# The last expert stage of a one-core model: 160 slots per top-1 expert, filled and emptied by matmuls

**Trace summary.** One profiled execution on the slowest core, in us unless ns is written; L12 is line 12 of the kernel. 1 busy time (PEld: TensorE's weight loads), 2 busy tenths in 40 slices (PEclk: granted clock), 3 DMA queues, 4 the chain that ended last, 5 costly groups with the idle time before them and its releaser, 6 DMA issues. The chain is left out here.

```text
span 4885.5 us, 88755 instructions
## 1 busy us (share of the span) xinstructions
PE 4191.7 (86%) x25541; PEld 2673.7 (55%) x25541; DVE 3488.4 (71%) x17559; ACT 2252.5 (46%) x7305; POOL 396.2 (8%) x322
## 2 busy tenths in 40 slices
PE   8999999999999998758888888888862479699879
PEld 6888888888888886523333333333331245232556
DVE  7888888888888886647677777777644569444435
ACT  4555555555555554326455555555532112233213
POOL 0000000000000000111111111111100100133100
PEclk9999999999999998869888888888875579799979
DMA  0000000000000000121222222222200001000001
GB/s 28 2 2 2 2 2 2 2 2 2 2 2 2 2 2 10 45 64 26 47 51 47 51 47 51 47 51 47 48 16 8 0 23 32 24 10 7 18 5 34
DMA packets 81174, 105.27 MB, mean 22 GB/s; under 512 B 25967, under 2 KB 74282, under 8 KB 78763
## 3 DMA queue, kind: packets, MB, share of 16 engines
q1 hardware_dynamic: 80747, 100.28, 8.5%
HBM read 69.17 MB, written 30.26 MB: 20 GB/s over the span
## 5 line engine op out<-in xcount | busy, mean ns | idle before, releaser
L287 DVE CUSTOM_DVE_ANT_0 I-219junk<-I-215encw,I-218expo,I-227rec 128x77 f32<-128x77 f32 x3072 | 941.5, 356 | 5.5
L1315 DVE TENSOR_REDUCE I-41383nmax<-ps 128x1 f32<-128x512 f32 x768 | 501.4, 684 | 225.8 <-PE ps L984 218.9
L1203 ACT ACTIVATE I-41386prob<-ps 128x512 f32<-128x512 f32 x768 | 428.6, 596 | 234.7 <-PE ps L1021 232.0
L265 ACT ACTIVATE I-217tanh_s<-ps 128x77 f32<-128x77 f32 x1024 | 241.3, 236 | 595.0 <-PE ps L245 595.0
L245 PEld LDWEIGHTS ps<-I-212hist,I-49small 128*128 128x128 f32 x2048 | 304.9, 188 | 296.9 <-DVE I-212hist L323 296.8
L245 PE MATMUL ps<-I-212hist,I-49small 128*128 128x77 f32 x2048 | 456.5, 304 | 0.1
L251 PE MATMUL ps<-I-217tanh_s,I-49small 128*128 128x77 f32 x2048 | 454.6, 304 | 0.0
L984 PE MATMUL ps<-I-41377kS,I-41376qS 96*128 96x512 bf16 x768 | 333.4, 460 | 127.2 <-DVE I-41383nmax L1315 57.7
L247 PE MATMUL ps<-I-212hist,I-216uh_h 128*128 128x128 f32 x2048 | 439.9, 296 | 0.0
L252 PE MATMUL ps<-I-212hist,I-49small 128*128 128x128 f32 x2048 | 439.8, 296 | 0.0
L273 ACT ACTIVATE I-223hh<-I-229gate_t,I-228pre,I-222rh 128x1 f32<-128x1 f32 x1024 | 395.4, 386 | 84.6
(11 more groups left out here) (511 smaller groups left out, 7463.1 us busy)
## 6 DMA issues: line engine op xcount, KB each, us to landing
I-41376qS<-parts SPq DMA_DIRECT2D x24, 768.0 KB, 7.5
parts<-I-41395room SPq DMA_DIRECT2D x36, 384.0 KB, 2.5
parts<-I-41395room SPq DMA_DIRECT2D x36, 256.0 KB, 2.2
I-41377kS<-parts SPq DMA_DIRECT2D x12, 768.0 KB, 8.0
parts<-I-41395room SPq DMA_DIRECT2D x36, 128.0 KB, 1.8
I-49small<-in_layers SPq DMA_DIRECT2D x6, 768.0 KB, 8.9
I-41376qS<-I-41385mrow SPq DMA_DIRECT2D x192, 2.0 KB
I-41376qS<-I-41392crow SPq DMA_DIRECT2D x192, 2.0 KB
```

Source lines behind the costliest of these rows:

```text
L287: return e.tensor_tensor_reduce(junk[:, 2 * g + b, :], encw[:, g, b, :], expo[:, b, :], inv[:, b:b + 1], rec[:, b, g:g + 1], ALU.mult, ALU ...
L1203: e.activation(prob[:, tau % 2, j, :], k.ps[:, b, :], ACT.Exp, scale=scale).then_inc(free[b], 1)
L1315: e.tensor_reduce(nmax[:, U % HG, i, j:j + 1], k.ps[:, use[0], :], AX.X, ALU.max, negate=True).then_inc(free[use[0]], 1)
```

**Starting point.**

- time, median of 3 runs: 4880.37 us (4876.05 to 4881.4)
- the profiled execution's own time: 4887.3 us
- its span: 4885.5 us
- TensorE (PE) busy: 4191.7 us, 86%
- VectorE (DVE) busy: 3488.4 us, 71%
- ScalarE (ACT) busy: 2252.5 us, 46%
- first matmul of the last router: 4730.90 us
- first matmul of the last experts: 4763.28 us
- store of the output issued: 4881.13 us

**Reference program.**

```python
x = h.reshape(T, Dh)                       # T = 1024, Dh = 128, E = 8, F_FF = 512
logits = x @ gate_w.T + gate_b
probs = jax.nn.softmax(logits, axis=-1)
idx = jnp.argmax(probs, axis=-1)
top_prob = jnp.max(probs, axis=-1)
one_hot = jax.nn.one_hot(idx, E, dtype=jnp.int32)
pos = jnp.take_along_axis(jnp.cumsum(one_hot, axis=0), idx[:, None], axis=1)[:, 0] - 1
keep = pos < capacity                      # capacity = 160
safe_pos = jnp.where(keep, pos, 0)
buf = jnp.zeros((E, capacity, Dh), dtype=x.dtype)
buf = buf.at[idx, safe_pos].add(x * keep[:, None].astype(x.dtype))
hdn = jax.nn.relu(jnp.einsum('ecd,edf->ecf', buf, w1) + b1[:, None, :])
eout = jnp.einsum('ecf,efd->ecd', hdn, w2) + b2[:, None, :]
gathered = eout[idx, safe_pos]
out = gathered * (top_prob * keep.astype(x.dtype))[:, None]
```

**Change tried.** A new function `top1_experts` replaces the router, the spreading stage, the experts and the store of the last layer, in one block. Each expert has 160 slots. VectorE builds zeros and ones that say which token lies in which slot (`to_slot`, tokens on the partitions) and the same the other way about (`to_token`, slots on the partitions). Matmuls with `to_slot` gather each expert's tokens into 160 columns; the two layers of that expert run on these columns; the outputs are turned in tiles of 128 slots; and matmuls with `to_token` bring all slots back to the tokens, summed in PSUM. One VectorE operation per tile multiplies by the top probability and adds to the stream, and the output is stored in two halves. All weights of the eight experts are loaded at the block's start.

```diff
--- before.py
+++ after.py
@@ -2534,6 +2534,234 @@
 
 
 
+SLOTS = 160
+NSLOT = 8 * SLOTS // P
+
+
+def top1_experts(nc, k, nT, tokens, acc, wr, bias, blocks, b2x, out):
+
+
+    E = 8
+    GROUP = 2 * SLOTS
+    with ExitStack() as ctx:
+        w = sbuf(ctx, nc, "w", [P, E, 4, 257])
+        to_slot = sbuf(ctx, nc, "to_slot", [P, NT, E * SLOTS])
+        to_token = sbuf(ctx, nc, "to_token", [P, NSLOT, B * T])
+        number = sbuf(ctx, nc, "number", [P, E * SLOTS])
+        place_row = sbuf(ctx, nc, "place_row", [P, B * T])
+        picked = [sbuf(ctx, nc, f"picked{u}", [P, SLOTS]) for u in range(2)]
+        hid = [sbuf(ctx, nc, f"hid{u}", [P, 4, SLOTS]) for u in range(2)]
+        outT = sbuf(ctx, nc, "outT", [P, E * SLOTS])
+        outs = sbuf(ctx, nc, "outs", [P, NSLOT, D])
+        tri_b, ones_b = (sbuf(ctx, nc, n, [P, P], BF16) for n in ("tri_b", "ones_b"))
+        lg, eq, low, kept, place = (sbuf(ctx, nc, n, [P, NT, E]) for n in ("lg", "eq", "low", "kept", "place"))
+        mask = sbuf(ctx, nc, "mask", [P, NT, E], BF16)
+        most, first, total, top, slot = (sbuf(ctx, nc, n, [P, NT]) for n in ("most", "first", "total", "top", "slot"))
+        rank, base, b2 = (sbuf(ctx, nc, n, [P, E]) for n in ("rank", "base", "b2"))
+        row1 = sbuf(ctx, nc, "row1", [P, 1])
+        numbers_of = sbuf(ctx, nc, "numbers_of", [P, NSLOT])
+        over = lambda v: v[:].unsqueeze(2).to_broadcast([P, NT, E])
+        each = lambda v: v.unsqueeze(1).to_broadcast([P, NT, E])
+        in_bank = lambda b: k.ps[:, b, 0:NT * E].rearrange("p (i w) -> p i w", w=E)
+        scores, before, const = in_bank(0), in_bank(1), k.ps[:, 4, :]
+        row_ps = k.ps[:, 2:4, :].rearrange("p b n -> p (b n)")
+        sum_of = lambda i: k.ps[:, 6 + i // TPB, (i % TPB) * P:(i % TPB + 1) * P]
+        full = [(SLOTS * (e + 1)) // P for e in range(E)]
+        tiles_of = [range(full[e - 1] if e else 0, full[e]) for e in range(E)]
+        names = ("consts bf logits masked counts lowered exps slots rows place_row step to_slot to_token gathered picked "
+                 "up hid down outT turned outs summed added stored ")
+        with stage(nc, names + " ".join(f"load{n}" for n in range(E))) as (block, s):
+            load = [s.load0, s.load1, s.load2, s.load3, s.load4, s.load5, s.load6, s.load7]
+
+            @block.sync
+            def _(e):
+                for n in range(E):
+                    e.dma_start(w[:, n], blocks[4 * n:4 * n + 4].rearrange("c p n -> p c n")).then_inc(load[n], 16)
+                rows = out.rearrange("(i p) d -> p i d", p=P)
+                for b in range(B):
+                    e.wait_ge(s.added, TPB * (b + 1))
+                    e.dma_start(rows[:, TPB * b:TPB * (b + 1), :], acc[:, TPB * b:TPB * (b + 1), :]).then_inc(s.stored, 16)
+                e.wait_ge(s.stored, 16 * B)
+
+            @block.tensor
+            def _(e):
+                for i in range(NT):
+                    mm = e.matmul(scores[:, i, :], nT[:, i * P:(i + 1) * P], wr, start=(i == 0), stop=True,
+                                  skip_group_check=True)
+                mm.then_inc(s.logits, 1)
+                e.matmul(const[:, 0:P], k.ones, k.tri, start=True, stop=True, skip_group_check=True)
+                e.matmul(const[:, P:P + 1], k.tri, k.ones[:, 0:1], start=False, stop=True, skip_group_check=True)
+                e.matmul(const[:, 2 * P:2 * P + E], b2x, k.ident[0:4 * E, 0:4 * E:4], start=False, stop=True,
+                         skip_group_check=True).then_inc(s.consts, 1)
+                e.wait_ge(s.masked, 1)
+                e.wait_ge(s.bf, 2)
+                e.matmul(before[:, :, :], tri_b[:], mask[:], start=True, stop=False, skip_group_check=True)
+                for j in range(NT - 1):
+                    mm = e.matmul(before[:, j + 1:, :], ones_b[:], mask[:, j:j + 1, :].to_broadcast([P, NT - 1 - j, E]),
+                                  start=False, stop=(j == NT - 2), skip_group_check=True)
+                mm.then_inc(s.counts, 1)
+                e.wait_ge(s.slots, 1)
+                for i in range(NT):
+                    mm = e.matmul(row_ps[:, i * P:(i + 1) * P], slot[:, i:i + 1].to_broadcast([P, P]), k.ident,
+                                  start=(i % TPB == 0), stop=True, skip_group_check=True)
+                mm.then_inc(s.rows, 1)
+
+                def gather(n):
+                    if n % 2 == 0:
+                        e.wait_ge(s.to_slot, NT * (n // 2 + 1))
+                    if n >= 2:
+                        e.wait_ge(s.picked, n - 1)
+                    for i in range(NT):
+                        mm = e.matmul(k.ps[:, n % 2, 0:SLOTS], tokens[:, i, :], to_slot[:, i, n * SLOTS:(n + 1) * SLOTS],
+                                      start=(i == 0), stop=(i == NT - 1))
+                    mm.then_inc(s.gathered, 1)
+
+                def up(n):
+                    e.wait_ge(s.picked, n + 1)
+                    e.wait_ge(load[n], 16)
+                    if n == 0:
+                        e.wait_ge(s.place_row, 2)
+                    for c in range(4):
+                        if n and c % 2 == 0:
+                            e.wait_ge(s.hid, 4 * (n - 1) + c + 2)
+                        mm = e.matmul(k.ps[:, 2 + c // 2, (c % 2) * SLOTS:(c % 2 + 1) * SLOTS], w[:, n, c, 0:P], picked[n % 2][:],
+                                      start=True, stop=True, skip_group_check=True)
+                        if c % 2:
+                            mm.then_inc(s.up, 1)
+
+                def down(n):
+                    e.wait_ge(s.hid, 4 * n + 4)
+                    if n:
+                        e.wait_ge(s.outT, n)
+                    for c in range(4):
+                        mm = e.matmul(k.ps[:, 4, 0:SLOTS], w[:, n, c, P:2 * P], hid[n % 2][:, c, :],
+                                      start=(c == 0), stop=(c == 3))
+                    mm.then_inc(s.down, 1)
+
+                def turn(n):
+                    e.wait_ge(s.outT, n + 1)
+                    if n:
+                        e.wait_ge(s.outs, n)
+                    for j in tiles_of[n]:
+                        mm = e.transpose(k.ps[:, 5, (j - tiles_of[n][0]) * P:(j - tiles_of[n][0] + 1) * P],
+                                         outT[:, j * P:(j + 1) * P], k.ident)
+                    mm.then_inc(s.turned, 1)
+
+                def back(n):
+                    e.wait_ge(s.outs, n + 1)
+                    e.wait_ge(s.to_token, tiles_of[n][-1] + 1)
+                    for i in range(NT):
+                        for j in tiles_of[n]:
+                            mm = e.matmul(sum_of(i), to_token[:, j, i * P:(i + 1) * P], outs[:, j, :],
+                                          start=(j == 0 and i % TPB == 0), stop=(j == NSLOT - 1), skip_group_check=True)
+                        if n == E - 1 and i % TPB == TPB - 1:
+                            mm.then_inc(s.summed, 1)
+
+                gather(0)
+                for n in range(E + 3):
+                    if n + 1 < E:
+                        gather(n + 1)
+                    if n < E:
+                        up(n)
+                    if 1 <= n < E + 1:
+                        down(n - 1)
+                    if 2 <= n < E + 2:
+                        turn(n - 2)
+                    if n >= 3:
+                        back(n - 3)
+
+            @block.scalar
+            def _(e):
+                e.activation(tri_b[:], k.tri, ACT.Copy).then_inc(s.bf, 1)
+                e.activation(ones_b[:], k.ones, ACT.Copy).then_inc(s.bf, 1)
+                e.wait_ge(s.lowered, 1)
+                e.activation(eq[:], low[:], ACT.Exp).then_inc(s.exps, 1)
+                e.wait_ge(s.rows, 1)
+                for b in range(B):
+                    e.activation(place_row[:, b * T:(b + 1) * T], k.ps[:, 2 + b, :], ACT.Copy).then_inc(s.place_row, 1)
+
+                def pick(n):
+                    e.wait_ge(s.gathered, n + 1)
+                    if n >= 2:
+                        e.wait_ge(s.up, 2 * n - 2)
+                    e.activation(picked[n % 2][:], k.ps[:, n % 2, 0:SLOTS], ACT.Copy).then_inc(s.picked, 1)
+
+                pick(0)
+                for n in range(E + 2):
+                    if n + 1 < E:
+                        pick(n + 1)
+                    if n < E:
+                        for c in range(4):
+                            if c % 2 == 0:
+                                e.wait_ge(s.up, 2 * n + c // 2 + 1)
+                            if n >= 2 and c == 0:
+                                e.wait_ge(s.down, n - 1)
+                            e.activation(hid[n % 2][:, c, :], k.ps[:, 2 + c // 2, (c % 2) * SLOTS:(c % 2 + 1) * SLOTS], ACT.Relu,
+                                         bias=w[:, n, c, 256:257]).then_inc(s.hid, 1)
+                    if 1 <= n < E + 1:
+                        e.wait_ge(s.down, n)
+                        e.activation(outT[:, (n - 1) * SLOTS:n * SLOTS], k.ps[:, 4, 0:SLOTS], ACT.Identity,
```

(77 more changed lines are left out.)

**Forecast.** Only the last 155 us change, bounded by the router's counting matmuls, then TensorE in the experts. Saving 17 us at the head and 55 us in the experts, less 1 us, makes 71 us: 4809 us, range 4795 to 4832.

**After the run.** The kernel now needs 1.7% less time.

The kernel after takes 4795.4 us (median of 4 runs, 4793.56 to 4799.9) against 4878.21 us before (4 runs): a ratio of 0.9832, 95% interval 0.9815 to 0.9849, or 82.8 us less. The forecast was 4809 us and 71 us less.

The account below looks back on a forecast made before the run.

Parts of the forecast that it names:

- The main cause: Last layer's experts: TensorE never rests for 116.6 us because every token goes through all 32 chunks; forecast 61 us instead.
- The counting: Last router: 72 passes of 8 columns hold TensorE 15.53 us at half clock; 8 wide bf16 matmuls count instead.
- the allowance on the expert part: New expert part: 4 us for beginning at half clock and 4 us for waits, added to 53 us of TensorE work.
- The head: Logits to first gather: 15.5 us from the same logits, some 15 small VectorE operations and eight masks; 17 us saved.
- 7.1: Tail from VectorE's end through the store: about 5.7 us as before plus 1.4 us for the last half's additions.
- The way to a slower kernel: Experts: clock 0.50 throughout doubles the 53 us, masks or weights stall TensorE 40 us more; about 4890 us, chance 0.02.

**Why the prediction was right, and where its sum was off.**

**The main cause was named.** The old loop took all 1,024 tokens through 32 chunks at TensorE's pace. Count the columns of all passes: a chunk has two matmuls of 512 columns and eight of 128, each shown as two passes, which is 4,096, and 32 chunks have 131,072. The new block has 128 matmuls of 160 columns and 80 of 128, again two passes each, and ten transposes of 128 columns in one pass: 62,720. At full clock a pass cost 0.84 to 0.87 ns per column in both kernels (four of 512 in 1.72 us, sixteen of 160 in 2.17 us, sixteen of 128 in 1.79 us), and TensorE had no idle time in the new expert part. That part fell from 116.6 to 55.8 us, 60.8 of the 80.5 us that the changed stretch lost, and the whole kernel from 4878.21 to 4795.4 us. The 68,352 columns fewer, at these rates, are worth 57 to 60 us of the 60.8; most of the rest is half clock, which cost the old loop 2.5 us (its first eight passes of 512 took 5.94 us instead of 3.44) and the new one 0.7. Issuing every gather twice lengthened the stretch by 16.8 us, and leaving out seven eighths of the gathers shortened it by 14.5 us, close to the 17.4 and 15.2 us that the matmuls alone would give. In the old loop VectorE waited 47.2 us for TensorE, and cutting its additions to 16 features left the kernel at 4877.23 against 4877.48 us, so it was not VectorE that the old loop waited for.

**The experts proper shrank far more than the time.** Their two layers fell from 131,072 to 20,480 columns. Gathering and returning by matmuls with zeros and ones cost 40,960 columns, twice the layers: in the new block the movement is the larger expense.

**The counting was sized right.** The forecast let the counting's 15.5 us vanish nearly whole from TensorE's path. With only the counting changed in the old kernel, that kernel lost 15.0 us, and the first expert matmul came 17.3 instead of 32.4 us after the router's first.

**The term of the sum that was most off is the allowance on the expert part**, forecast as 53 us of matmuls plus 4 us for half clock and 4 us for waits. The matmuls were right: 54.6 us measured with everything in it, 53.9 without the half clock. The waits of TensorE were zero. Half clock cost 0.7 us; the 4 us were more than the 2.5 us that the old loop itself had lost to it. It was so little because the row matmuls that stand directly ahead of the gathers were what ran at the low level, and the granted clock rose about 1.3 us after the first gather:

```profile
4730.00:4731.00 1.00, 1.00 (x7) 1.00 (x6) 1.00 (x5) 0.05 (x1) 0.00 (x0) 0.50 1.05 331
4731.00:4732.00 1.00, 1.00 (x5) 1.00 (x5) 1.00 (x5) 1.00 (x2) 0.00 (x0) 0.50 0.15 46
4732.00:4733.00 1.00, 1.00 (x8) 1.00 (x8) 1.00 (x4) 0.04 (x1) 0.00 (x0) 0.96 0.01 4
4733.00:4734.00 1.00, 1.00 (x10) 1.00 (x9) 1.00 (x5) 0.24 (x1) 0.00 (x0) 1.00 0.00 0
```

In these windows of the new kernel the third figure from the end is the granted clock: 0.50, the 1.2 GHz level, until 4732 us, then 2.4 GHz. The 0.7 us belong to this execution: with every gather issued twice, after the same code, half clock cost the gathers 0.15 us.

**The head was 2.4 us too long**, 15.5 us forecast and 13.1 measured, and it came this close by luck. The terms that the forecast named add up to 11.0 us: the logits, 3.6, some 15 VectorE operations of 0.25 us, 3.8, and eight masks of 0.46 us, 3.7. The other 4.5 us of its 15.5 have no source. In the trace the logits took 3.6 us; VectorE then needed 26 operations and 5.9 us until the slot numbers were ready, ten of them (2.06 us) for a table of numbers that the sum did not name; and 3.6 us passed in the 16 passes that lay the slot numbers out as a row, which it left out. The masks, which it put in series, ran beside these passes and were done earlier, since each took 0.30 us (32 in 9.56 us). The 0.46 us came from an operation with two tensor inputs, 1.23 us for 1,024 elements; the comparison has one tensor and a scalar, and ten of 1,024 elements took 6.71 us. The Trainium skill, "VectorE: DVE Perf Modes", section "Mode 2×_2P — use both read ports for one tensor", states that a float32 operation with one tensor source in SBUF runs at twice the rate and one with two tensors does not; the trace agrees, 0.67 against 1.23 us.

**What makes up the miss of 13.6 us.** The changed stretch was forecast at 83.6 us (15.5, 61 and 7.1) and took 74.1 (13.1, 54.6 and 6.4): 9.5 us. The median before moved down by 2.2 us with its fourth run. The remaining 1.9 us lie ahead of the changed code and within the scatter of its runs, 6.3 us among the four of the kernel after. The time fell almost on the low end of the range, 4795 us, and two of the four runs lay below it. All three parts were forecast too long, so nothing cancelled between them: the mechanism was right and the margins were too wide on one side.

**The way to a slower kernel did not open.** It needed half clock throughout and VectorE or the weights holding TensorE up. The clock was full from 4732 us, VectorE had 14.0 us of work in the 54.6, and the weights had been moved by 4732 us, as the transfer rate falls from 331 through 46 to 4 GB/s.

**What to carry to other kernels.**

Where a loop's chain of waits is one engine without a gap, add up the columns of that engine's passes before and after at the rate of the trace, and add an allowance for waits only where the chain shows one: here the count alone was within 2 us and the allowances made the largest part of the miss. Count columns only for wide passes: 128 was the narrowest width at which the count held, and the old counting's passes of 8 columns cost almost as much as passes of 128. Gathering by matmuls with zeros and ones pays when it takes fewer columns than it removes; with eight experts it took twice those of the experts' layers and still halved the time. A counting step made of many narrow float32 matmuls can be had for almost nothing as a few wide bf16 ones, since the operands are only zeros and ones, which bf16 holds exactly. Width and type were changed together here; by an estimate from the 0.216 us of one narrow pass, eight wide float32 matmuls (16 passes) would have taken 3.5 us of the old 15.5, so most of the gain would come from the smaller number of passes.

**What the runs showed of the hardware that was not expected.**

- A VectorE multiply-add from PSUM hardly gets shorter with fewer elements: in the old loop an operation took 0.264 us for 128 per partition and 0.234 us for 16. What sets this floor the runs do not show.
- A float32 pass of 8 columns cost almost as much as one of 128. At the 1.2 GHz level the old counting's 72 passes of 8 columns took 15.53 us, 0.216 us each, and the new block's 16 row passes of 128 columns took 3.58 us from their start to the first gather's, 0.224 us each.
- From 512 columns down to 128 the cost of a float32 pass stayed proportional to its columns, at 0.84 to 0.87 ns per column and full clock. TensorE's weight loads were busy for 54.40 of 54.59 us in the new block and for 82.51 of 116.56 us in the old loop, at nearly the same rate per column. The Trainium skill, "Perfetto Trace Analysis", section "Identifying the Most-Contended Engine", judges how much is left in TensorE by the useful rate and the loads' busy share, not by the matmuls' busy share. Here the loads' share was 99.7% and 71% while the matmuls had no gap in either loop, so by itself it did not show that the old loop had nothing left.
- The same code did not meet the rise of the granted clock at the same place. In the new block it rose from the 1.2 to the 2.4 GHz level about 1.3 us after the first gather began; with every gather issued twice, in the windows from 4738 us, about 0.2 us after it. In both TensorE had worked without a break since the row matmuls. In the old kernel it rose at about 4768 us, in the first experts' layer, 4.9 us after that layer's first matmul, and with only the counting changed 3.0 us after it.
